# A recurrent mixer's r product on GpSimd, its small vectors in PSUM, and state-space inputs 34 rounds apart

### Which function is being tuned?

```python
# layer 0, mixer: B=16 sequences, T=256 tokens, H=16 heads of D=16
def step(state, rkv):                       # state: (B, H, D, D)
    r_t, k_t, v_t = rkv
    pred = jnp.einsum('bhij,bhj->bhi', state, k_t)
    err = pred - v_t
    state = dec * state - et * (err[..., :, None] * k_t[..., None, :])
    n = jnp.maximum(jnp.sqrt(jnp.sum(state * state, axis=(-2, -1), keepdims=True)), 1e-08)
    state = state * jnp.where(n > max_norm, max_norm / n, 1.0)
    wkv = jnp.einsum('bhij,bhj->bhi', state, r_t)
    return (state, wkv)
...
# layer 1, state-space block, up to the scan's inputs
x = x + _L1_attn_ref(_layernorm(x, axis=-1), ...)
xn = x * jax.lax.rsqrt(jnp.mean(x * x, axis=-1, keepdims=True) + EPS) * norm_w
xc, z = jnp.split(xn @ in_proj_w.T, 2, axis=-1)
xc = silu(causal depthwise convolution of xc, 4 taps)
Bx, Cx, dt = xc @ B_w.T, xc @ C_w.T, jax.nn.softplus(xc @ dt_w.T + dt_b) + 0.0001
```

### What does the change do?

In the mixer scan the product with r becomes a program of GpSimd, one instruction a token, released by VectorE's product with k of the next token. The root, what is made of it (`inv`), `raw`, `pred` and a copy of `dec` lie in PSUM banks 4 and 7; the context's fourth projection moves from bank 4 to bank 0. VectorE's inversion of the root now follows the sum `raw`. In the state-space inputs the waves of four sequences enter 34 rounds apart, not 40, and x of the next wave is loaded 16 rounds into the one before.

```diff
@@ Context.tensor, Context.scalar
-                m = project(T_, self.chip.bank[1 + n], lhsT, rhs, col=t * C)
+                m = project(T_, self.chip.bank[(1, 2, 3, 0)[n]], lhsT, rhs, col=t * C)
...
@@ mixer_scan
-    raw, pred, err = sb("raw", [P, 2 * D]), sb("pred", [P, 2 * D]), sb("err", [P, 2, D])
+    err = sb("err", [P, 2, D])
+    raw, pred, dec_held = bank[7][:, 128:128 + 2 * D], bank[7][:, 192:192 + 2 * D], bank[7][:, 256:258]
...
-    n2, root, inv, fdec = sb("n2", [P, 2]), sb("root", [P, 2]), sb("inv", [P, 2]), sb("fdec", [P, 2])
+    n2, fdec = sb("n2", [P, 2]), sb("fdec", [P, 2])
+    root, inv = bank[4][:, 0:2], bank[7][:, 320:322]
...
@@ tensor
-                T_.wait_ge(*multiplied_r.at(q))
+                T_.wait_ge(*multiplied_r.at((q + 1) * GR - 1))
...
@@ r_product of VectorE goes, a program of GpSimd comes
+    def gpsimd(G):
+        for n in range(T):
+            if n % CH == 0:
+                G.wait_ge(*steps[n // CH % 2].at(n // CH // 2))
+            if n >= 2 * GR and n % GR == 0:
+                G.wait_ge(*summed_r.at(n // GR - 2))
+            if n < T - 1:
+                G.wait_ge(*multiplied.at(n + 1))
+            else:
+                G.wait_ge(*state.at(n))
+            G.tensor_tensor(rprod[:, n // GR % 2, n % GR, :, :].rearrange("p (e i) j -> p e i j", e=2), S_[:, (n + 1) % 2, :, :, :],
+                            rep(R_[:, n, :, :], 2, D), ALU.mult).then_inc(multiplied_r.sem, 1)
...
@@ step of VectorE
-        V.tensor_tensor(prod[:, :, :, :], now, rep(K_[:, t, :, :], 2, D), ALU.mult).then_inc(*own.up())
-        multiplied = own.now()
+        V.tensor_tensor(prod[:, :, :, :], now, rep(K_[:, t, :, :], 2, D), ALU.mult).then_inc(multiplied.sem, 1)
+        V.wait_ge(*multiplied.at(t))
+        V.tensor_reduce(raw, prod[:, :, :, :].rearrange("p e i j -> p (e i) j"), AX.X, ALU.add).then_inc(*own.up())
         if t:
-            r_product(V, t)
             V.wait_ge(*rooted.at(t - 1))
-            V.tensor_scalar(inv[:, :], root[:, :], 1.0 / max_norm, 1.0, ALU.mult, ALU.max).then_inc(*own.up())
-        inverted = own.now()
-        V.wait_ge(*multiplied)
-        V.tensor_reduce(raw[:, :], prod[:, :, :, :].rearrange("p e i j -> p (e i) j"), AX.X, ALU.add).then_inc(*own.up())
-        if t:
-            V.wait_ge(*inverted)
-            V.reciprocal(FF[:, t, :], inv[:, :]).then_inc(*own.up())
+            V.tensor_scalar(inv, root, 1.0 / max_norm, 1.0, ALU.mult, ALU.max).then_inc(*own.up())
+            V.wait_ge(*own.now())
+            V.reciprocal(FF[:, t, :], inv).then_inc(*own.up())
         V.wait_ge(*own.now())
-        V.tensor_tensor(by_e(pred[:, :]), by_e(raw[:, :]), rep(FF[:, t, :], 2, D), ALU.mult).then_inc(*own.up())
+        V.tensor_tensor(by_e(pred), by_e(raw), rep(FF[:, t, :], 2, D), ALU.mult).then_inc(*own.up())
         predicted = own.now()
-        V.tensor_tensor(fdec[:, :], FF[:, t, :], dec[:, :], ALU.mult).then_inc(*own.up())
+        V.tensor_tensor(fdec[:, :], FF[:, t, :], dec_held, ALU.mult).then_inc(*own.up())
...
@@ before the new state is written
+        if t > 1:
+            V.wait_ge(*multiplied_r.at(t - 2))
...
@@ ssm_inputs
+    def load(S, b):
+        z = st.slots[b % 4]
+        S.dma_start(z.x[:, :, :], rows(dr["x1"][b])).then_inc(z.x_loaded.sem, DMA)
+
     def sync(S, b, z, i):
-        if i:
-            S.wait_ge(*z.x_stored.at(i - 1))
-        S.dma_start(z.x[:, :, :], rows(dr["x1"][b])).then_inc(z.x_loaded.sem, DMA)
         yield from nothing(7)
         S.wait_ge(*z.x_ready.at(i))
         S.dma_start(rows(dr["x2"][b]), z.x[:, :, :]).then_inc(z.x_stored.sem, DMA)
         yield
         yield
-        yield from nothing(5 * IB)
+        yield from nothing(6)
+        if b + 4 < B:
+            S.wait_ge(*z.x_stored.at(i))
+            load(S, b + 4)
+        yield from nothing(5 * IB - 6)
...
-    S, SPAN = nc.sync, 40
+    S, SPAN = nc.sync, 34
...
+    for b in range(4):
+        load(S, b)
```

More of the change, by code:

```diff
@@ L535, in scalar @@
         for n in range(4):
-            layer, src = n // 2, self.chip.bank[1 + n][:, :]
+            layer, src = n // 2, self.chip.bank[(1, 2, 3, 0)[n]][:, :]
             A.wait_ge(*self.projected.at(b, n + 1))
@@ L574, in mixer_scan @@
     half, state, rooted = st.mark("first_head_ready"), st.mark("state"), st.mark("rooted")
-    squared, multiplied_r, summed_r, cut = st.mark("squared", 2), st.mark("r_multiplied"), st.mark("r_summed"), st.mark("r_cut")
+    squared, multiplied, multiplied_r, summed_r, cut = st.mark("squared", 2), st.mark("multiplied"), st.mark("r_multiplied"), st.mark("r_summed"), st.mark("r_cut")
     measured, spread_root, spread_ready = st.mark("measured"), st.mark("spread_root"), st.mark("spread_ready")
@@ L653, in scalar @@
                 A.wait_ge(*squared.at(t, e + 1))
-            A.activation(root[:, :], n2[:, :], ACT.Sqrt).then_inc(rooted.sem, 1)
+            A.activation(root, n2[:, :], ACT.Sqrt).then_inc(rooted.sem, 1)
             next(work, None)
@@ L668, in vector @@
         V.wait_ge(*own.now())
+        V.tensor_copy(dec_held, dec[:, :]).then_inc(*own.up())
         V.tensor_tensor(et32[:, :, :], one32[:, :, :], rep(et[:, :], 2, D), ALU.mult).then_inc(*own.up())
@@ L678, in vector @@
             step(V, t)
-        V.wait_ge(*state.at(T - 1))
-        r_product(V, T)
         V.wait_ge(*rooted.at(T - 1))
-        V.tensor_scalar(inv[:, :], root[:, :], 1.0 / max_norm, 1.0, ALU.mult, ALU.max).then_inc(*own.up())
+        V.tensor_scalar(inv, root, 1.0 / max_norm, 1.0, ALU.mult, ALU.max).then_inc(*own.up())
         V.wait_ge(*own.now())
-        V.reciprocal(FF[:, T, :], inv[:, :]).then_inc(*own.up())
+        V.reciprocal(FF[:, T, :], inv).then_inc(*own.up())
         V.wait_ge(*own.now())
@@ L733, in step @@
             V.wait_ge(*state.at(t - 1))
-        V.tensor_tensor(prod[:, :, :, :], now, rep(K_[:, t, :, :], 2, D), ALU.mult).then_inc(*own.up())
-        multiplied = own.now()
+        V.tensor_tensor(prod[:, :, :, :], now, rep(K_[:, t, :, :], 2, D), ALU.mult).then_inc(multiplied.sem, 1)
+        V.wait_ge(*multiplied.at(t))
+        V.tensor_reduce(raw, prod[:, :, :, :].rearrange("p e i j -> p (e i) j"), AX.X, ALU.add).then_inc(*own.up())
         if t:
-            r_product(V, t)
             V.wait_ge(*rooted.at(t - 1))
-            V.tensor_scalar(inv[:, :], root[:, :], 1.0 / max_norm, 1.0, ALU.mult, ALU.max).then_inc(*own.up())
-        inverted = own.now()
-        V.wait_ge(*multiplied)
-        V.tensor_reduce(raw[:, :], prod[:, :, :, :].rearrange("p e i j -> p (e i) j"), AX.X, ALU.add).then_inc(*own.up())
-        if t:
-            V.wait_ge(*inverted)
-            V.reciprocal(FF[:, t, :], inv[:, :]).then_inc(*own.up())
+            V.tensor_scalar(inv, root, 1.0 / max_norm, 1.0, ALU.mult, ALU.max).then_inc(*own.up())
+            V.wait_ge(*own.now())
+            V.reciprocal(FF[:, t, :], inv).then_inc(*own.up())
         V.wait_ge(*own.now())
-        V.tensor_tensor(by_e(pred[:, :]), by_e(raw[:, :]), rep(FF[:, t, :], 2, D), ALU.mult).then_inc(*own.up())
+        V.tensor_tensor(by_e(pred), by_e(raw), rep(FF[:, t, :], 2, D), ALU.mult).then_inc(*own.up())
         predicted = own.now()
-        V.tensor_tensor(fdec[:, :], FF[:, t, :], dec[:, :], ALU.mult).then_inc(*own.up())
+        V.tensor_tensor(fdec[:, :], FF[:, t, :], dec_held, ALU.mult).then_inc(*own.up())
         V.wait_ge(*predicted)
-        V.tensor_tensor(err[:, :, :].rearrange("p e i -> p (e i)"), pred[:, :], VV[:, t, :, :].rearrange("p e i -> p (e i)"),
+        V.tensor_tensor(err[:, :, :].rearrange("p e i -> p (e i)"), pred, VV[:, t, :, :].rearrange("p e i -> p (e i)"),
                         ALU.subtract).then_inc(*own.up())
@@ L767, in mixer_scan @@
     scalar(nc.scalar)
+    gpsimd(nc.gpsimd)
     vector(nc.vector)
```

### What did one profiled run look like?

The page is one execution under the profiler, slowest core; times in us unless marked ns, Lnnn a source line. Parts: engine busy times, 40 slices in busy tenths (PEclk is TensorE's granted clock), DMA queues, the critical chain, the costliest instruction groups (busy, mean ns, idle before and its releaser), DMA issues. The chain is left out here.

```text
span 7283.9 us, 185174 instructions
## 1 busy us (share of the span) xinstructions
PE 6034.3 (83%) x76196; PEld 4349.7 (60%) x76196; DVE 5791.4 (80%) x10537; ACT 3452.1 (47%) x7490; POOL 3111.7 (43%) x1651
## 2 busy tenths in 40 slices
PE   6455555589997779999999999999778869999999
PEld 4455555477776655555555555555455548888888
DVE  8899999555555769999999999999555558788776
ACT  4333333233332357777777777778345422222221
POOL 1000000111110019999999999999422212222322
PEclk8767677799998889999999999999789979999999
DMA  3211111211101340112111121111111110000000
GB/s 101 59 44 46 39 44 44 63 34 34 41 20 62 112 135 24 43 35 64 40 38 45 35 64 38 40 46 29 43 51 41 36 72 9 8 9 8 9 9 6
DMA packets 385855, 312.95 MB, mean 43 GB/s; under 512 B 169443, under 2 KB 354790, under 8 KB 384646
## 3 DMA queue, kind: packets, MB, share of 16 engines
q1 hardware_dynamic: 382566, 300.75, 14.2%
q10 hardware_dynamic: 2464, 0.26, 0.0%
HBM read 193.93 MB, written 106.95 MB: 41 GB/s over the span
## 5 line engine op out<-in xcount | busy, mean ns | idle before, releaser
L1865 POOL TENSOR_TENSOR ss_ch<-ss_h,ss_c_all 128x1024 f32<-128x1024 f32 x1024 | 2401.3, 2397 | 164.2 <-DVE ss_h L1888 126.4
L1888 DVE TENSOR_TENSOR_SCAN ss_h<-ss_decay,banks 128x1024 f32<-128x1024 f32 x1024 | 2259.8, 2268 | 171.8 <-PE banks L1785 167.2
L1785 PE MATMUL banks<-ss_diag,ss_dxT 128*32 128x256 f32 x32768 | 1985.4, 383 | 87.6 <-ACT ss_diag L1835 72.2
L1785 PEld LDWEIGHTS banks<-ss_diag,ss_dxT 128*32 128x32 f32 x32768 | 1003.6, 110 | 897.9 <-DVE ss_h L1888 260.2
L1844 ACT ACTIVATE ss_decay<-ss_dt,ss_neg_a 128x510 f32<-128x510 f32 x2048 | 1359.6, 711 | 302.2 <-DVE ss_h L1888 295.9
L627 PE MATMUL banks<-ms_rprod,ident 128*128 128x128 f32 x2048 | 466.9, 400 | 510.0 <-DVE ms_rprod L713 510.0
L1835 ACT ACTIVATE ss_diag<-ident,ss_bT 128x128 f32<-128x128 f32 x2048 | 694.8, 387 | 224.1 <-PE banks L1785 215.3
L627 PEld LDWEIGHTS banks<-ms_rprod,ident 128*128 128x128 f32 x2048 | 432.0, 264 | 539.7 <-DVE ms_rprod L713 476.1
L2194 POOL TENSOR_TENSOR pk_blockhot<-pk_onehot,pk_parts 128x2048 bf16<-128x2048 bf16 x96 | 345.4, 3626 | 936.5 <-DVE pk_parts L2435 936.5
L1792 PE MATMUL banks<-ss_ch,ss_stacked 128*32 128x256 f32 x8192 | 639.3, 383 | 80.0 <-POOL ss_ch L1865 80.0
L1047 DVE TENSOR_REDUCE l_nmax<-banks 128x2 f32<-128x512 f32 (+1 forms) x512 | 318.2, 622 | 342.5 <-PE banks L1032 341.0
(11 more groups left out here) (295 smaller groups left out, 9725.9 us busy)
## 6 DMA issues: line engine op xcount, KB each, us to landing
ss_c_all<-keep_cn SPq DMA_DIRECT2D x512, 64.0 KB, 2.1
ss_dt<-keep_dt SPq DMA_DIRECT2D x256, 128.0 KB, 3.7
keep_v<-ms_cx_values SPq DMA_DIRECT2D x32, 512.0 KB, 2.8
l_va<-keep_v SPq DMA_DIRECT2D x32, 512.0 KB, 5.5
l_kf<-keep_k SPq DMA_DIRECT2D x32, 256.0 KB, 3.3
keep_x<-l_x SPq DMA_DIRECT2D x32, 256.0 KB, 2.2
keep_xc<-si_xc SPq DMA_DIRECT2D x16, 512.0 KB, 3.9
keep_zs<-si_zs SPq DMA_DIRECT2D x16, 512.0 KB, 4.8
```

The source lines that it names most:

```text
L1785: m = T_.matmul(inp[u % 2][s * CB:(s + 1) * CB, g, :, t * P:(t + 1) * P], inputs[i % 2][0][:, g, t, u * CB:(u + 1) * CB], diag[slot][:, g, ...
L1865: G_.tensor_tensor(whole(ch[u % CHS]), whole(h[u % 4]), whole(c_all[slot]), ALU.mult).then_inc(weighed, 1)
L1888: V.tensor_tensor_scan(whole(h[u % 4]), whole(decay[u % 4]), whole(inp[u % 2]), 0.0, ALU.mult, ALU.add).then_inc(scanned, 1)
```

### What were the times without the change?

| what | value |
| --- | --- |
| time, median of 3 runs | 7271.49 us (7265.84 to 7278.98) |
| the profiled execution: its time, its span | 7285.74 us, 7283.9 us |
| busy: TensorE, VectorE, ScalarE, GpSimd | 6034.3, 5791.4, 3452.1, 3111.7 us |
| granted clock of TensorE, mean | 0.914 |
| mixer scan: first and last start of the product with k | 245.1 and 1330.9 us |
| state-space inputs: first load of x issued | 2270.8 us |
| state-space scan behind it: first scan instruction | 2709.7 us |

### What happened to the run time?

Change in run time: -1.8%.

The changed kernel takes 7148.69 us (median of 4 runs, 7145.28 to 7154.64) against 7275.23 us (4 runs, 7265.84 to 7293.82): 127 us less, a ratio of 0.9824 with a 95% interval of 0.9803 to 0.9845.

What follows compares the result with a forecast made beforehand. VectorE was taken to set the pace of the mixer scan's 256 dependent steps; 7271 us less 80 for the scan and 35 for the state-space inputs gave 7156 us, range 7095 to 7215.

Steps and rivals of the forecast that it cites:

- The scan: Mixer scan: moving the product with r off VectorE saves 0.31 us a step, 80 us over 256 steps.
- The sum starts 0.57 us sooner: Mixer scan step: without the product with r on VectorE, the sum over k starts 0.57 us sooner.
- 0.20 us is given back: Mixer scan step: inversion and reciprocal now follow the sum; sum's start to pred's takes 0.98 us instead of 0.78.
- PSUM costs a few hundredths: Mixer scan step: tiles in PSUM may cost the chain of small instructions a few hundredths of a us more.
- GpSimd fits in: Mixer scan step: GpSimd's product takes 1.2 us and ends about 2.0 us in, before the outer product at 2.2.
- The other side: Mixer scan: GpSimd's product stays 2.4 us and holds the outer product; step about 4.9 us, kernel 7430 us; slower 0.07.
- The state-space inputs: State-space inputs: waves entering six rounds sooner and x loaded ahead save 35 us, from 20 and 15 us.
- the loads: State-space inputs: of VectorE's 29.0 us waiting for x, some 20 us should go with x loaded ahead.
- waves six rounds closer: State-space inputs: overlap of one wave's end with the next one's norms fills 15 us of other idle time.
- its work would stay: State-space inputs: VectorE's work itself stays, so not all of eighteen rounds is won.

### Why was the prediction right?

The forecast was 7156 us, 115 us less than the kernel before, and 7148.69 us was measured, 127 us less. The main cause of the outcome, 127 us less, is that a product of 128 x 512 with r left VectorE, the engine that paces 256 dependent steps of the mixer scan. With it put back alone, the rest of the change kept, the kernel took 7272.38 us against 7148.69, and its scan 1121.0 us against 1002.8. The second cause is in the state-space inputs: the new stage put alone into the kernel before took 7234.07 us beside 7284.99 us. But the first gain was there to be had only because the small tiles lie in PSUM: with them in SBUF the kernel took 7296.66 us. The forecast gave PSUM no part in the gain; in that it was lucky.

- **The scan.** Forecast 80 us; the traces show 83.0 (1085.8 to 1002.8 us), and the scan's change alone took 7200.38 us beside 7284.99. The read step fell from 4.16 to 3.83 us, where 0.31 us less was forecast.
- **The sum starts 0.57 us sooner.** It does: 0.73 us into the step instead of 1.29, 0.56 us.
- **0.20 us is given back, as the inversion now follows the sum, and PSUM costs a few hundredths.** From the sum's start to pred's 1.00 us pass, where 0.98 was forecast and 0.78 was before. The forecast took off 0.06 us more for PSUM, a size that no row gave; the chain came out 0.02 us longer than forecast, and so the step gained 0.33 us, not 0.31. The root is in PSUM 0.86 us into the step (1002.80 less 1001.94) and delays nothing.
- **GpSimd fits in.** It needs 1.27 us, where 1.2 was estimated, and ends 2.14 us into the step in front of an outer product at 2.19, where 2.0 and 2.2 were forecast. The margin is 0.05 us in this step and 0.15 by the median of the scan's steps. The forecast named the outer product as the only thing in its way and gave no reason why the small instructions in between should be safe. They are because of where their tiles lie: with all of them in SBUF the kernel took 7296.66 us, and an inversion of two elements a partition grew from 0.16 to 0.73 us by the median, to 0.01 to 0.04 us behind GpSimd's end. With only the inversion's tiles in PSUM it took 7193.34 us, and pred, then with two inputs in SBUF, grew from 0.20 to 0.36 us. The forecast counted PSUM as a small cost alone; it is what the gain of the scan rests on.
- **The other side.** A product of 2.4 us that holds the outer product was priced at a step of about 4.9 us and 7430 us. With the product made twice, the outer product took 1.62 us, the step 4.75 us and the kernel 7399.78 us (with the waves 40 rounds apart). The mechanism is real; the condition for it, a product that doesn't shrink with its size, was not met.
- **The state-space inputs: the term that was mis-sized.** Forecast 35 us, measured 47.2 (438.9 to 391.7 us). With x loaded ahead and the waves still 40 rounds apart the stage took 414.8 us: 24 us for the loads, where 20 were forecast, and so 23 us for waves six rounds closer, where 15 were. VectorE's idle time in the stage fell by 43 us, from 139.6 to 96.3, at the same work; that its work would stay was right. By the waits, the early loads took 24 us off, the wait for softplus' logarithm 10 us, and the waits for TensorE's projections some 9 us (56.0 to 50.4 and 5.8 to 2.6). The granted clock of TensorE in the stage rose from 0.86 to 0.91 at the same time, and what it gave of the 23 us is not shown.

The parts then sum to 130 of the 136 us between the two spans. Which single rounds gave the 23 us of the closer waves was not tried. Nor was it tried which of the inversion's two tiles has to be in PSUM, or whether the copy of `dec` has to be: with all in SBUF the instruction that reads it ran behind GpSimd's product, and nothing was seen of it beside the product.

### What carries over to other kernels?

When one engine paces a loop of dependent steps, moving a piece of its work to GpSimd pays what the piece costs on the path only if the instructions that run meanwhile are of kinds that GpSimd doesn't exclude; list them, with where each input lies, before moving anything. An inversion of two elements a partition cost 145 us in the scan here with its tiles in SBUF, more than the 118 us of the product of 512 elements that was moved. And lay the moved work so that it ends before the next instruction with two inputs in SBUF: a product that overran it added 0.93 us a step.

### What did the runs show of the hardware?

- The hold, in which a VectorE instruction lasts until GpSimd's product has ended, falls on very small instructions too. A tensor_scalar of 128 x 2, SBUF to SBUF, went from 0.16 to 0.73 us by the median beside a GpSimd product reading SBUF; the same instruction with its tiles in PSUM took 0.16 us, and a reduction from SBUF to SBUF took 0.69 us beside the same product.
- The profile shows the hold as a longer instruction, not as idle time in front of it, so VectorE looks busier: with all small tiles in SBUF the waits list of the scan names none of it, though 145 us went there. It shows where the duration of one form is compared with the same form elsewhere, and its end with GpSimd's.
- A held instruction finishes soon after the release, by its elements: 0.01 to 0.04 us with 2, 0.03 to 0.06 us with 32, 0.54 to 0.56 us with 512 elements a partition, over more than 230 steps each, where undisturbed they take 0.16, 0.19 and 0.69 us. So each ended some 0.14 us sooner after the release than its whole duration.
- GpSimd's product of two float32 tiles took 1.27 us for 512 elements and 2.40 for 1024 a partition. VectorE did not slow the one of 512: it took 1.26 us also where it kept the outer product waiting.
